# Moving one pair of weighted states per step from VectorE to ScalarE and GpSimd, in four of eight steps of a selective scan

## The chip, the cores and the metric

One core of a Trainium2 chip runs the whole program. The metric is device time in microseconds, from launch to end; the median of three runs is compared.

## The reference, cut to what is computed

A two-layer image model in float32 on an input of (2, 96, 48, 48). The part that matters here is layer 0's four-direction selective scan over E = 192 channels, N = 16 states and L = 2304 positions in each of K = 4 directions:

```python
dlt = jax.nn.softplus(dlt)                                   # (b, k, d, l)
dA  = dlt[..., None] * A_log[None, :, :, None, :]            # (b, k, d, l, n)
phi = jnp.exp(-jnp.cumsum(dA, axis=3))
dbx = dlt[..., None] * jnp.swapaxes(b, 2, 3)[:, :, None] * xs[..., None]
h   = phi * jnp.cumsum(dbx / (phi + 1e-12), axis=3)
y   = jnp.einsum('bkdln,bknl->bkdl', h, c) + Ds[None, :, :, None]
```

The cumulative sums run along l. The four directions are added up afterwards; a gate, a convolutional block, a spectral attention and a feed-forward block follow and are not touched.

## The kernel before

The program is a sequence of blocks: `front` (norm, projection, convolution), `scan`, `gate`, `conv_mlp`, `spectral_in`, `spectral`, `ffn`. Only `scan` is changed.

`scan` lays the four directions end to end along time and cuts them into 73 chunks of 127 positions (`ROWS`). Positions lie on partitions; a 128th row carries the state from one chunk to the next. A *step* j is one chunk of one image (two images, so 146 steps: image j % 2, chunk j // 2). Four chunks form a *group*, so a group is eight steps, and work that is done once per group falls on fixed places j mod 8.

In one step the engines share the work of 16 states x 192 channels as eight *pairs* p of two states:

- TensorE multiplies the running sums by A (`fill`, kind "z", line 480) into one of two PSUM banks `n_ps_z`; ScalarE takes exp of it (`decay`, line 588, six per step) to get `phi`, then a logarithm (`guard_log`, line 600, three) and another exp (`gain`, line 605, three) to get 1 / (phi + eps).
- VectorE's `drive` (line 809) multiplies that gain by b (a number per position, in `bc`) and by the input dt * x, which lies in PSUM (`n_ps_x`), and writes `xs`: one instruction per state, two per pair.
- TensorE's `triangle` (line 517) multiplies a pair of `xs` by a triangular matrix of ones, which is the cumulative sum along the 127 positions, into one of three PSUM banks `n_ps_s`. It waits until the pair three back has left its bank.
- VectorE's `weigh` (line 819) multiplies the sum in PSUM by `phi` and by C (again in `bc`) back into `xs`: one instruction per state, two per pair.
- GpSimd adds the eight weighted pairs up (`halve`, `add_half`, `add_quads`, lines 711, 715, 724); TensorE turns the result and adds the rest (`sum_states`, line 545), for two steps at once in every even step; ScalarE copies it (`copy_y`, line 634) and GpSimd adds it to `ysum` (lines 740, 751).

The engines' orders are written out by hand. VectorE alternates `weigh(j, p)` and `drive(j + 1, p)` for p = 0 to 7. TensorE runs two triangles ahead of VectorE (`LEAD = 2`) and puts z products between them for steps j + 2 and j + 3. ScalarE works two steps ahead: four decays, a log, a decay, a log, a decay, a gain, a log and two gains of step j + 2. Once per group come, at fixed places: the projection on TensorE (kind "dbc", line 490, place 4) with its copy on ScalarE (line 617), the softplus on ScalarE with two table loads (lines 576 and 579, place 5), three running sums on VectorE (line 831, place 6), their splitting on GpSimd (lines 692 to 701, places 7 and 0), and the copy of b and C to `bc` (`copy_bc`, line 626, place 1). At three borders between directions GpSimd also builds a block-diagonal matrix `ad` (`spread`, line 667) after steps 10, 46 and 82, and z products of a border chunk are cut into bands.

Of the kernel before, what the change touches and what calls it, by code (L numbers as in the profile page):

```python
# [22 lines left out]
ALU = mybir.AluOpType  # L23
ACT = mybir.ActivationFunctionType
AX = mybir.AxisListType

B, C, H, W = 2, 96, 48, 48
# [61 lines left out]
ROWS = 127  # L89
BEGIN = [k * ((L // ROWS) * ROWS + 32) for k in range(K)]  # L90
NCH = -(-(BEGIN[-1] + L) // ROWS)
GCH = 4
# [22 lines left out]
NT = len(TERMS) * DE  # L115
DBC = B * R + 2 * B * N
PR, ZR, LEAD = 4, 3, 2
AHEAD = 4


# [194 lines left out]
def scan(nc, d, s):  # L315

    with ExitStack() as ctx:
# [30 lines left out]
            Count(sem("n_half_step")), sem("n_quad_done"))  # L348
        xg_in, zc_out, wdt_in = sem("n_xg_in"), sem("n_zc_out"), [sem(f"n_wdt_in{i}") for i in range(2)]
        z_in = [sem(f"n_z_in{i}") for i in range(ZR)]  # L350
        border_in = s.border_in
        block = ctx.enter_context(nc.Block())

# [20 lines left out]
        due = lambda s_, lead: group_at.get(s_ + lead)  # L374
        FROM, UNTIL = -12, STEPS + 1
        DBC_LEAD, DT_LEAD, CUM_LEAD, PART_LEAD, BC_LEAD = 12, 11, 10, 9, 7

        def bank_items(s_):

# [86 lines left out]
        def _(pe):  # L466
# [40 lines left out]
            def triangle(j, p):  # L507
                i = 8 * j + p
                pe.wait_ge(x_done, i + 1)
                if i >= 3:  # L510
                    pe.wait_ge(w_done, i - 2)
                n = ROWS if chunk_of(j) == 0 else ROWS + 1
                tri = s.tri
                if chunk_of(j) in borders:
                    pe.wait_ge(border_in, 16 * (borders.index(chunk_of(j)) + 1))
                    tri = s.border
                nc.tensor.matmul(ps_s[0:ROWS + 1, i % 3, 0:2 * E], tri[0:n, :],  # L517
                                 xs[0:n, j % B, p * 2 * E:(p + 1) * 2 * E], start=True, stop=True).then_inc(tri_mm, 1)
# [46 lines left out]
        @block.scalar  # L565
        def _(act):
            act.preload_act_table_set("natural_log_exp_and_others")

            def softplus(g):
                if g:  # L570
                    act.wait_ge(dtx_done, g)
                    act.wait_ge(parts_done, 3 * g)
                for u in range(TILES):
                    act.wait_ge(dt_mm, TILES * g + u + 1)
                    for k, _, n, at_ in runs_of[g]:
                        ins = nc.scalar.activation(dt[:, u, at_:at_ + n], ps_z[:, at["dt", g, u] % 2, at_:at_ + n], ACT.Softplus,  # L576
                                                   bias=s.evec[:, 1 if u == 1 else 0, EV_DT + k:EV_DT + k + 1])
                    ins.then_inc(soft, 1)
                act.preload_act_table_set("natural_log_exp_and_others")

            def decay(j, q):
                act.wait_ge(z_mm, ZQ * j + q + 1)
                if q == 0 and j >= PR:
                    act.wait_ge(w_done, 8 * (j - PR + 1))
                if q == 0 and j == 0:
                    act.wait_ge(s.xi_stored, 16 * TILES)
                    act.wait_ge(dtx_done, 1)
                nc.scalar.activation(phi[0:ROWS + 1, j % PR, q * BANK:(q + 1) * BANK],  # L588
                                     ps_z[0:ROWS + 1, at["z", j, q] % 2, :], ACT.Exp, scale=-1.0).then_inc(phi_done, 1)

            wide = lambda h: slice(h * 2 * BANK, (h + 1) * 2 * BANK)

            def guard_log(j, h):
                act.wait_ge(phi_done, ZQ * j + 2 * h + 2)
                if h == 0:
                    if j >= 2:
                        act.wait_ge(x_done, 8 * (j - 1))
                    else:
                        act.wait_ge(s.turned_stored, 16 * TILES)
                nc.scalar.activation(gs[0:ROWS, j % 2, wide(h)], phi[0:ROWS, j % PR, wide(h)], ACT.Ln,  # L600
                                     bias=s.eps[0:ROWS, 1:2]).then_inc(log_done, 1)

            def gain(j, h):
                act.wait_ge(log_done, 3 * j + h + 1)
                nc.scalar.activation(gs[0:ROWS, j % 2, wide(h)], gs[0:ROWS, j % 2, wide(h)], ACT.Exp,  # L605
                                     scale=-1.0).then_inc(g_done, 1)

            def copy_dbc(g):
                act.wait_ge(dbc_mm, g + 1)
                if g:  # L610
                    act.wait_ge(dt_mm, TILES * g)
                    act.wait_ge(bc_mm, g)
                for at_, n in gaps_of[g]:
                    link(act, pads, nc.scalar.activation(dbc[:, at_:at_ + n], s.ident[0:DBC, 0:n], ACT.Copy, scale=0.0))
                for k, _, n, at_ in runs_of[g]:
                    src = ps_z[0:DBC, at["dbc", g, 0] % 2, at_:at_ + n]
                    ins = nc.scalar.activation(dbc[:, at_:at_ + n], src[:, ::-1] if k % 2 else src, ACT.Copy)
                ins.then_inc(dbc_copied, 1)

            def copy_bc(g):  # L620
                n = held[g] // ROWS
                act.wait_ge(bc_mm, g + 1)
                act.wait_ge(set_up, 2)
                if g >= 2:
                    act.wait_ge(w_done, 8 * first[g - 1])
                nc.scalar.activation(bc[0:ROWS, g % 2, 0:n, :],
                                     ps_z[0:ROWS, at["bc", g, 0] % 2, 0:n * 64].rearrange("p (c m) -> p c m", m=64),
                                     ACT.Copy).then_inc(bc_copied, 1)

            def copy_y(ci):  # L630
                act.wait_ge(y_mm, ci + 1)
                if ci:
                    act.wait_ge(y_added, ci)
                nc.scalar.activation(stage[:, :], ps_y[:, 0:TILES * ROWS], ACT.Copy).then_inc(y_copied, 1)

            for s_ in range(FROM, UNTIL):
                j = s_ + 2
                if real(j):
                    for q in range(4):
                        decay(j, q)  # L640
                    guard_log(j, 0)
                    decay(j, 4)
                    guard_log(j, 1)
                    decay(j, 5)
                    gain(j, 0)
                    guard_log(j, 2)
                    gain(j, 1)
                    gain(j, 2)
                if s_ % 2 == 0 and real(s_ - 2):
                    copy_y((s_ - 2) // 2)  # L650
                if (g := due(s_, DBC_LEAD)) is not None:
                    copy_dbc(g)
                if (g := due(s_, BC_LEAD)) is not None:
                    copy_bc(g)
                if (g := due(s_, DT_LEAD)) is not None:
                    softplus(g)

        @block.gpsimd
        def _(pool):
# [37 lines left out]
            def split_rest(g):  # L697
# [3 lines left out]
                p_.tensor_tensor(parts[:, 2, :, cols], dt[:, :, cols], parts[:, 1, :, cols],  # L701
                                 ALU.subtract).then_inc(parts_done, 1)

            def halve(j, i):
                if j and i == 0:
                    pool.wait_ge(quad_done, j)
                if i >= 2:
                    pool.wait_ge(half_step.sem, half_step.n)
                pool.wait_ge(w_done, 8 * j + 2 * i + 2)
                x = xs[0:ROWS, j % B, i * 4 * E:(i + 1) * 4 * E]  # L710
                p_.tensor_tensor(half[:, min(i, 1), :], x[:, 0:2 * E], x[:, 2 * E:4 * E], ALU.add).then_inc(halved, 1)  # L711

            def add_half(j, i):
                pool.wait_ge(halved, 4 * j + i + 1)
                half_step.inc(p_.tensor_tensor(half[:, 0, :], half[:, 0, :], half[:, 1, :], ALU.add))  # L715
# [45 lines left out]
            for s_ in range(FROM, UNTIL):  # L761
                if real(s_):
                    halve(s_, 0)
                    halve(s_, 1)
                    add_half(s_, 1)
                    halve(s_, 2)
                    add_half(s_, 2)
                    halve(s_, 3)
                    add_quads(s_)
# [20 lines left out]
        def _(dve):  # L790
# [22 lines left out]

            def weigh(j, p):
                i = 8 * j + p
                dve.wait_ge(tri_mm, i + 1)
                for h in range(2):
                    n = 2 * p + h
                    ins = v_.scalar_tensor_tensor(by_gd(xs[0:ROWS + 1, j % B, n * E:(n + 1) * E]),  # L819
                                                  by_state(phi[0:ROWS + 1, j % PR, :], n), scalar(j, ROWS + 1, 1, n),  # L820
                                                  by_gd(ps_s[0:ROWS + 1, i % 3, h * E:(h + 1) * E]), ALU.mult, ALU.mult)
                ins.then_inc(w_done, 1)
# [942 lines left out]
class State:  # L1765
# [5 lines left out]
    def sem(self, name):  # L1771
        return self.ctx.enter_context(self.nc.semaphore(name))
# [164 lines left out]
```

## Time and profile before

| what | us |
|---|---|
| median of three runs (2429.61 to 2430.39) | 2430.09 |
| the profiled execution | 2428.44 |
| its span, first to last instruction | 2426.6 |
| busy in it: TensorE / VectorE / ScalarE / GpSimd | 2086.6 / 1996.5 / 1727.6 / 1445.1 |

The profile is of one execution. Busy time is the time in which an engine has at least one instruction under way; the rows name an instruction by its line in the kernel, with the tile that it writes, an arrow, and the tiles that it reads. In brackets at the end of a row stands how long the engine had been idle and what ended that.

### The profile page before, as it was taken

To read this page: it belongs to the slowest core of one execution; us is meant where nothing else is said; L and a number is where in the kernel's file an instruction comes from. 1 tells how busy PE (TensorE), PEld (TensorE's weight loads), DVE (VectorE), ACT (ScalarE), POOL (GpSimd) and SP (SyncE) were. 2 spreads that over 40 slices of the span, in tenths; PEclk is the share of its full clock that TensorE was granted. 3 is DMA by queue.
4 is the path that set the end of the run, shared out by engine and by line. 5 is a ranking of instruction groups with operands and counts; after the bars stand their busy time and mean duration, and the time that the engine had idled before them with its cause. 6 is when DMAs were issued, how large, how long until landed. Compare 5 with 4: busy or idle time off the path is not lost. (4 is left out here: it accounts for less than half of the span.)

```text
span 2426.6 us, 31211 instructions
## 1 busy us (share of the span) xinstructions
PE 2086.6 (86%) x8844; PEld 1227.7 (51%) x8844; DVE 1996.5 (82%) x5164; ACT 1727.6 (71%) x2341; POOL 1445.1 (60%) x1324
## 2 busy tenths in 40 slices
PE   6578988989888888989889898898898895799996
PEld 3234544544444444445445444444454552499982
DVE  7379999998998999999999989999994597733337
ACT  2288888888888888888888888888992542233346
POOL 3566986876877877879868868778776000000001
PEclk9779999999999999999989999999999997799996
DMA  2331221221211211212212212112112100103011
GB/s 70 130 72 38 49 57 25 57 57 25 61 42 38 61 44 38 59 37 50 57 22 60 57 25 60 42 39 51 34 23 54 30 0 2 37 1 81 1 46 34
DMA packets 221584, 107.16 MB, mean 44 GB/s; under 512 B 187733, under 2 KB 217485, under 8 KB 219978
## 3 DMA queue, kind: packets, MB, share of 16 engines
q1 hardware_dynamic: 221138, 104.52, 17.5%
q8 instruction: 76, 1.25, 0.2%
q14 instruction: 90, 0.74, 0.1%
q0 software_dynamic: 112, 0.53, 0.1%
q10 hardware_dynamic: 168, 0.12, 0.0%
HBM read 74.90 MB, written 30.21 MB: 43 GB/s over the span
## 5 line engine op out<-in xcount | busy, mean ns | idle before, releaser
L517 PE MATMUL n_ps_s<-s_u,s_tri 128*128 128x384 f32 (+1 forms) x2240 | 989.7, 530 | 152.8 <-DVE s_u L819 150.6
L819 DVE SCALAR_TENSOR_TENSOR s_u<-s_phi,n_bc,n_ps_s 128x192 f32<-128x192 f32 x2336 | 846.8, 401 | 91.3 <-PE n_ps_s L517 91.3
L809 DVE SCALAR_TENSOR_TENSOR s_u<-s_u,n_bc,n_ps_x 127x192 f32<-127x192 f32 x2336 | 847.5, 401 | 10.7 <-ACT s_u L605 4.8
L711 POOL TENSOR_TENSOR n_half<-s_u 127x384 f32<-127x384 f32 x584 | 581.1, 1001 | 260.4 <-DVE s_u L819 246.9
L588 ACT ACTIVATE s_phi<-n_ps_z 128x512 f32<-128x512 f32 x876 | 508.8, 595 | 153.5 <-PE n_ps_z L480 151.7
L517 PEld LDWEIGHTS n_ps_s<-s_u,s_tri 128*128 128x128 f32 (+1 forms) x2240 | 354.2, 196 | 397.6 <-issue 212.7
L600 ACT ACTIVATE s_u<-s_phi,s_eps 127x1024 f32<-127x1024 f32 x438 | 501.5, 1145 | 0.0
L605 ACT ACTIVATE s_u<-s_u 127x1024 f32<-127x1024 f32 x438 | 447.0, 1057 | 0.0
L480 PE MATMUL n_ps_z<-n_ad,n_z 96*128 96x256 bf16 (+3 forms) x1848 | 355.9, 288 | 35.6 <-ACT s_phi L588 17.8
L480 PEld LDWEIGHTS n_ps_z<-n_ad,n_z 96*128 96x128 bf16 (+3 forms) x1848 | 172.4, 102 | 369.0 <-issue 188.0
L715 POOL TENSOR_TENSOR n_half<-n_half 127x384 f32<-127x384 f32 x292 | 316.3, 1083 | 22.9
L1722 POOL TENSOR_TENSOR s_x<-s_x,q_y 96x512 f32<-96x512 f32 x9 | 10.5, 1166 | 348.8 <-ACT q_y L1715 348.8
L545 PEld LDWEIGHTS n_ps_y<-s_ident,n_quad 127*128 127x128 f32 x1168 | 143.4, 194 | 26.3 <-POOL n_quad L724 7.8
L724 POOL TENSOR_TENSOR n_quad<-n_half 127x384 f32<-127x384 f32 x146 | 145.8, 999 | 11.5
L545 PE MATMUL n_ps_y<-s_ident,n_quad 127*128 127x127 f32 x1168 | 144.3, 277 | 6.0 <-POOL n_quad L724 6.0
L1563 ACT ACTIVATE p_v<-p_ps 96x384 f32<-96x384 f32 x48 | 41.7, 870 | 123.9 <-PE p_ps L1484 80.1
L1578 DVE COPY p_v<-p_ps 96x384 f32<-96x384 f32 x48 | 41.2, 858 | 88.9 <-PE p_ps L1484 44.8
L498 PE MATMUL n_ps_z<-n_dbc,s_wdt 12*128 12x508 f32 (+7 forms) x132 | 70.5, 653 | 26.2 <-ACT n_dt L576 24.8
L681 POOL TENSOR_TENSOR s_low<-n_dt,n_xg 128x1524 f32<-128x1524 f32 (+7 forms) x21 | 58.5, 2788 | 50.5 <-ACT n_dt L576 49.9
L1341 POOL MEMSET a_xn<- 1x4608 f32 x1 | 3.9, 3932 | 138.8 <-POOLq L1010 138.8
L831 DVE TENSOR_TENSOR_SCAN n_dt<-n_dt,n_cum_last 128x508 f32<-128x508 f32 (+4 forms) x54 | 69.8, 1296 | 18.9 <-POOL s_low L681 18.9
L1484 PE MATMUL p_ps<-s_f,s_hri 96*96 96x192 f32 x384 | 65.1, 335 | 10.3 <-PEq L1315 10.3
(206 smaller groups left out, 2377.8 us busy)
## 6 DMA issues: line engine op xcount, KB each, us to landing
n_z<-zc_scratch SPq DMA_DIRECT2D x876, 47.6 KB, 2.5
zc_scratch<-n_parts SPq DMA_DIRECT2D x54, 381.0 KB, 3.1
n_xg<-xi_scratch SPq DMA_DIRECT2D x14, 762.0 KB, 4.5
s_tw<-in_tw SPq DMA_DIRECT2D x8, 648.0 KB, 5.0
xi_scratch<-s_phi SPq DMA_DIRECT2D x3, 1152.0 KB, 4.2
xi_scratch<-s_u SPq DMA_DIRECT2D x3, 1152.0 KB, 8.2
p_ti<-in_ti SPq DMA_DIRECT2D x8, 432.0 KB, 3.9
s_low<-in_x SPq DMA_DIRECT2D x2, 864.0 KB, 8.7
```

What stands on the lines that cost most here:

```text
L480: mm = nc.tensor.matmul(ps_z[r0:r1, i % 2, h * N * DE:(h + 1) * N * DE], zt[:, a % ZR, pos, r0:r1], ad[:, k % 2, gd, :], start=True, stop= ...
L498: mm = nc.tensor.matmul(ps_z[:, i % 2, at_:at_ + n], s.wdt[:, k % 2, q, :], dbc[0:B * R, at_:at_ + n], start=True, stop=True)
L517: nc.tensor.matmul(ps_s[0:ROWS + 1, i % 3, 0:2 * E], tri[0:n, :], xs[0:n, j % B, p * 2 * E:(p + 1) * 2 * E], start=True, stop=True).then_i ...
L545: mm = nc.tensor.matmul(ps_y[:, t * ROWS:(t + 1) * ROWS], src, unit, start=(a == 0), stop=(a == len(srcs) - 1))
L588: nc.scalar.activation(phi[0:ROWS + 1, j % PR, q * BANK:(q + 1) * BANK], ps_z[0:ROWS + 1, at["z", j, q] % 2, :], ACT.Exp, scale=-1.0).then ...
L600: nc.scalar.activation(gs[0:ROWS, j % 2, wide(h)], phi[0:ROWS, j % PR, wide(h)], ACT.Ln, bias=s.eps[0:ROWS, 1:2]).then_inc(log_done, 1)
L605: nc.scalar.activation(gs[0:ROWS, j % 2, wide(h)], gs[0:ROWS, j % 2, wide(h)], ACT.Exp, scale=-1.0).then_inc(g_done, 1)
L711: p_.tensor_tensor(half[:, min(i, 1), :], x[:, 0:2 * E], x[:, 2 * E:4 * E], ALU.add).then_inc(halved, 1)
L715: half_step.inc(p_.tensor_tensor(half[:, 0, :], half[:, 0, :], half[:, 1, :], ALU.add))
L724: p_.tensor_tensor(quad[:, j % B, :, lo:lo + E], two(0), two(1), ALU.add).then_inc(quad_done, 1)
L809: ins = v_.scalar_tensor_tensor(by_gd(xs[0:ROWS, j % B, n * E:(n + 1) * E]), by_state(gs[0:ROWS, j % 2, :], n), scalar(j, ROWS, 0, n), by_ ...
L819: ins = v_.scalar_tensor_tensor(by_gd(xs[0:ROWS + 1, j % B, n * E:(n + 1) * E]), by_state(phi[0:ROWS + 1, j % PR, :], n), scalar(j, ROWS + ...
```

## The change

A pair p = 4 (states 8 and 9) of the steps at places 1, 2, 3 and 4 of each group is no longer weighed by VectorE. ScalarE copies its sums out of PSUM times C (`scale_states`, two copies with a scale per partition, all 128 rows, behind the sixth decay), and GpSimd multiplies the pair by `phi` in place (`weigh_states`, one instruction of 127 rows x 384). Two semaphores, `scaled` and `weighed`, take the place of `w_done` for that pair: the triangle that reuses its bank waits for `scaled`, GpSimd's third `halve` for `weighed`; other counts of `w_done` are corrected by `by_dve`.

```diff
+ACT_PAIR, ACT_STEPS = 4, (1, 2, 3, 4)
...
+        shared = lambda j: j % (B * GCH) in ACT_STEPS
+        shared_to = [sum(shared(i) for i in range(j)) for j in range(STEPS + 1)]
+        by_dve = lambda pairs: pairs - shared_to[pairs // 8] - (pairs % 8 > ACT_PAIR and shared(pairs // 8))
...
             def triangle(j, p):
                 i = 8 * j + p
                 pe.wait_ge(x_done, i + 1)
-                if i >= 3:
-                    pe.wait_ge(w_done, i - 2)
+                if i >= 3 and (i - 3) % 8 == ACT_PAIR and shared((i - 3) // 8):
+                    pe.wait_ge(scaled, shared_to[(i - 3) // 8 + 1])
+                elif i >= 3:
+                    pe.wait_ge(w_done, by_dve(i - 2))
...
+            def scale_states(j):
+                i = 8 * j + ACT_PAIR
+                act.wait_ge(tri_mm, i + 1)
+                for h in range(2):
+                    n = 2 * ACT_PAIR + h
+                    col = j % B * 2 * N + N + n
+                    ins = nc.scalar.activation(xs[0:ROWS + 1, j % B, n * E:(n + 1) * E],
+                                               ps_s[0:ROWS + 1, i % 3, h * E:(h + 1) * E], ACT.Copy,
+                                               scale=bc[0:ROWS + 1, group_of(j) % 2, chunk_of(j) % GCH, col:col + 1])
+                ins.then_inc(scaled, 1)
...
                     decay(j, 5)
+                    if real(s_) and shared(s_):
+                        scale_states(s_)
                     gain(j, 0)
...
+            def weigh_states(j):
+                pool.wait_ge(scaled, shared_to[j + 1])
+                pair = lambda ap: ap.rearrange("p (n g e) -> p n g e", n=2, e=DE)
+                n = 2 * ACT_PAIR
+                x = pair(xs[0:ROWS, j % B, n * E:(n + 2) * E])
+                state = phi[0:ROWS, j % PR, :].rearrange("p (g n e) -> p n g e", n=N, e=DE)[:, n:n + 2]
+                p_.tensor_tensor(x, x, state, ALU.mult).then_inc(weighed, 1)
...
                     add_half(s_, 1)
+                    if shared(s_):
+                        weigh_states(s_)
                     halve(s_, 2)
...
             def weigh(j, p):
                 i = 8 * j + p
+                if p == ACT_PAIR and shared(j):
+                    return
                 dve.wait_ge(tri_mm, i + 1)
```

The waits of `decay` on the reuse of `phi` and of `copy_bc` on the reuse of `bc` are widened in the same way, by `weighed` and `scaled`.

## Rows read from the trace of the kernel before

**Rows 1.** The page, part 1: busy time, share of the span, instructions.

```profile
PE 2086.6 (86%) x8844; PEld 1227.7 (51%) x8844; DVE 1996.5 (82%) x5164; ACT 1727.6 (71%) x2341; POOL 1445.1 (60%) x1324
```

**Rows 2.** The page, costliest groups: busy, mean ns, idle before, releaser.

```profile
L819 DVE SCALAR_TENSOR_TENSOR s_u<-s_phi,n_bc,n_ps_s 128x192 f32<-128x192 f32 x2336 | 846.8, 401 | 91.3 <-PE n_ps_s L517 91.3
```

**Rows 3.** Busy time by stretch: steps 73 (place 1), 76 (4), 78 (6).

```profile
core 0: us, PE busy (x) PEld busy (x) DVE busy (x) ACT busy (x) POOL busy (x), PEclk, DMA share, GB/s
1003.99:1014.39 10.40, 8.93 (x39) 4.56 (x37) 10.40 (x33) 9.04 (x12) 10.09 (x9) 1.00 0.18 62
...
1035.19:1045.60 10.41, 9.59 (x46) 5.83 (x45) 10.41 (x34) 8.99 (x13) 7.02 (x8) 1.00 0.15 29
...
1057.35:1076.56 19.21, 17.25 (x61) 8.55 (x59) 15.16 (x38) 15.96 (x21) 12.40 (x9) 0.73 0.08 17
```

**Rows 4.** Timeline of VectorE, steps 76 and 77: start, duration, instruction.

```profile
1040.39 0.72 DVE L819 SCALAR_TENSOR_TENSOR s_u<-s_phi,n_bc,n_ps_s 128x192 f32<-128x192 f32 x2
...
1049.54 0.74 DVE L819 SCALAR_TENSOR_TENSOR s_u<-s_phi,n_bc,n_ps_s 128x192 f32<-128x192 f32 x2 [1.27 <-PE n_ps_s L517]
```

**Rows 5.** Timeline of TensorE: step 76; then the y sums of steps 12 and 84.

```profile
1041.26 0.89 PE L517 MATMUL n_ps_s<-s_u,s_tri 128*128 128x384 f32 x2
1041.98 1.95 PE L545 MATMUL n_ps_y<-s_ident,n_quad 127*128 127x127 f32 x16
1043.77 1.46 PE L517 MATMUL n_ps_s<-s_u,s_tri 128*128 128x384 f32 x4
...
1048.69 0.81 PE L517 MATMUL n_ps_s<-s_u,s_tri 128*128 128x384 f32 x2
...
286.96 1.28 PE L545 MATMUL n_ps_y<-s_ident,n_quad 127*128 127x127 f32 x10
...
1135.45 2.05 PE L545 MATMUL n_ps_y<-s_ident,n_quad 127*128 127x127 f32 x16
```

**Rows 6.** Timeline of ScalarE, steps 73, 74 and 76.

```profile
1011.47 2.00 ACT L605 ACTIVATE s_u<-s_u 127x1024 f32<-127x1024 f32 x2
1014.41 0.38 ACT L626 ACTIVATE n_bc<-n_ps_z 127x256 f32<-127x256 f32 x1 [0.94 <-PE n_ps_z L503]
...
1020.07 0.59 ACT L588 ACTIVATE s_phi<-n_ps_z 128x512 f32<-128x512 f32 x1
...
1040.25 0.60 ACT L588 ACTIVATE s_phi<-n_ps_z 128x512 f32<-128x512 f32 x1
1040.73 1.06 ACT L605 ACTIVATE s_u<-s_u 127x1024 f32<-127x1024 f32 x1
```

**Rows 7.** Groups of ScalarE's instructions by shape, whole span.

```profile
L1123 ACT ACTIVATE c_xpad<-c_ps,c_aff 128x384 f32<-128x384 f32 x36 | 22.9, 670 | 14.1 <-PE c_ps L1066 12.1 <-DVE c_aff L1195 2.1
...
L193 ACT ACTIVATE f_xpad<-f_ps 128x384 f32<-128x384 f32 x18 | 8.9, 492 | 11.3 <-PE f_ps L253 11.3
...
L626 ACT ACTIVATE n_bc<-n_ps_z 127x256 f32<-127x256 f32 x18 | 6.9, 383 | 15.3 <-PE n_ps_z L503 15.3
```

**Rows 8.** Timeline of GpSimd, steps 73, 11, and 82 to 83.

```profile
1012.67 1.96 POOL L711 TENSOR_TENSOR n_half<-s_u 127x384 f32<-127x384 f32 x2
...
1019.03 1.00 POOL L724 TENSOR_TENSOR n_quad<-n_half 127x384 f32<-127x384 f32 x1
...
284.97 1.00 POOL L724 TENSOR_TENSOR n_quad<-n_half 127x384 f32<-127x384 f32 x1
...
1122.72 5.36 POOL L667 TENSOR_TENSOR n_ad<-s_a_part,s_eye 96x3072 bf16<-96x3072 bf16 x1
...
1134.39 1.00 POOL L724 TENSOR_TENSOR n_quad<-n_half 127x384 f32<-127x384 f32 x1
```

**Rows 9.** Timeline of VectorE and GpSimd, step 78: a running sum.

```profile
1068.16 1.27 DVE L831 TENSOR_TENSOR_SCAN n_dt<-n_dt,n_cum_last 128x508 f32<-128x508 f32 x1
1068.44 1.79 POOL L715 TENSOR_TENSOR n_half<-n_half 127x384 f32<-127x384 f32 x1
```

**Rows 10.** Timeline of TensorE, step 34, whose z products are in bands.

```profile
545.98 0.91 PE L517 MATMUL n_ps_s<-s_u,s_tri 128*128 128x384 f32 x2
...
547.71 0.91 PE L517 MATMUL n_ps_s<-s_u,s_tri 128*128 128x384 f32 x2
```

More of the change, by code:

```diff
@@ L350, in scan @@
         z_in = [sem(f"n_z_in{i}") for i in range(ZR)]
+        scaled, weighed = sem("n_scaled"), sem("n_weighed")
         border_in = s.border_in
@@ L583, in decay @@
                 if q == 0 and j >= PR:
-                    act.wait_ge(w_done, 8 * (j - PR + 1))
+                    act.wait_ge(w_done, by_dve(8 * (j - PR + 1)))
+                    if shared(j - PR):
+                        act.wait_ge(weighed, shared_to[j - PR + 1])
                 if q == 0 and j == 0:
@@ L624, in copy_bc @@
                 if g >= 2:
-                    act.wait_ge(w_done, 8 * first[g - 1])
+                    act.wait_ge(w_done, by_dve(8 * first[g - 1]))
+                    act.wait_ge(scaled, shared_to[first[g - 1]])
                 nc.scalar.activation(bc[0:ROWS, g % 2, 0:n, :],
@@ L648, in _ @@
                     gain(j, 2)
+                elif real(s_) and shared(s_):
+                    scale_states(s_)
                 if s_ % 2 == 0 and real(s_ - 2):
@@ L708, in halve @@
                     pool.wait_ge(half_step.sem, half_step.n)
-                pool.wait_ge(w_done, 8 * j + 2 * i + 2)
+                if i == ACT_PAIR // 2 and shared(j):
+                    pool.wait_ge(weighed, shared_to[j + 1])
+                pool.wait_ge(w_done, by_dve(8 * j + 2 * i + 2))
                 x = xs[0:ROWS, j % B, i * 4 * E:(i + 1) * 4 * E]
```

## The prediction

> **What bounds the kernel now.** I read the page first. VectorE (82% of the span) and TensorE (86%) look alike as averages [rows 1]; VectorE's `weigh` instruction (L819) alone fills 847 us, 2336 times, and its only notable idle time, 91 us, is waiting for TensorE's triangular product [rows 2]. Then the stretches of single scan steps (a step is one j; its place is j mod 8, because a group of 4 chunks times 2 images is 8 steps). In places 0 to 4 and 7 a step takes 10.40 us and VectorE is busy for all of it; ScalarE is busy for about 9 (places 1 and 4 are shown) [rows 3]. A step is 32 VectorE instructions, in pairs that follow each other every 0.65 us: 16 x 0.65 = 10.40. So in most steps VectorE is the bound, and a pair less is worth up to 0.65 us. Place 6 is different: 19.21 us for the same pairs, with VectorE idle for 4 us and TensorE's granted clock at 0.73 [rows 3]. There the chain runs through the group's set-up (projection on TensorE, softplus on ScalarE, running sums).
>
> That chain begins in place 4. Below, times in a step count from its first `weigh`, which in the step shown (place 4) is at 1035.19 [rows 3]. VectorE's pair for p=4 starts at 1040.39 [rows 4]; TensorE's triangle for p=7, which reuses the PSUM bank that this pair frees, starts at 1041.26, that is +6.07; then TensorE goes on without a wait of its own on VectorE: the y sum at 1041.98, two triangles at 1043.77, the group's projection, and the triangle for p=2 of the next step at 1048.69 [rows 5]. VectorE gets it at 1049.54, after a wait of 1.27 [rows 4]. From triangle 7 to that `weigh` is 8.28 us whatever VectorE does meanwhile.
>
> **The change, part by part.** *VectorE.* 73 of 146 steps lose one pair: 0.65 us each, 47 us if nothing else bound.
>
> *ScalarE.* It gains two copies of 128 x 192 from PSUM with a scale read per partition. The trace has no such instruction. A plain copy of 256 columns takes 383 ns and one of 384 takes 492, so 0.85 ns a column, and 192 columns 328; activations of 384 columns with both scale and bias read per partition take 670, so one such operand adds (670 - 492) / 2 = 89 [rows 7]. That makes 0.42 us. ScalarE starts an instruction about 0.11 before the one before has ended (the one of 0.59 at 1040.25 is followed at 1040.73) [rows 6], so a copy takes 0.31 of ScalarE's time and the two 0.62. Bounds: 0.44 for the two without the operand's price, 1.1 if each took the 670 of the nearest row whole; I take 0.62, since both parts of it are measured.
>
> They stand behind the sixth decay. That one starts at 1040.25, +5.06, the next slot is +5.54, and the second copy ends at +5.54 + 0.31 + 0.42 = 6.27 [rows 6]. Triangle 7 now waits for this and not for VectorE: it starts at about +6.35 instead of +6.07. Queued behind it on TensorE are the y sum (even steps only), the next step's triangles and in place 4 the projection.
>
> *Place by place.* Place 1 (odd, no y sum): triangle 7 is needed at +8.45, so 0.28 later costs nothing; 0.65 gained. Place 3: the same, 0.65 gained; ScalarE, which starts it some 0.2 late, ends its last gain at +10.35, and VectorE wants it at 9.75 + 0.65 = 10.40, so it just fits. Place 4: the y sum, the projection and the rest follow triangle 7 at a fixed 8.28, so the `weigh` of place 5 comes 0.28 later; VectorE's 0.65 only lengthens its wait there, from 1.3 to about 2.2. Lost: 0.28. Place 2: ScalarE's iteration in place 1 ended with the last gain at 1011.47 + 2.00 = 1013.47, +9.48, and the copy of `bc` followed at +10.42, held by TensorE [rows 3, 6]. With 0.62 more the gain ends at +10.1, and the copy can start at about +10.06: only 0.36 earlier than before, while VectorE's step is 0.65 shorter. The sixth decay in place 2 was at 1020.07, +5.68 [rows 6]; it moves to 5.68 + 10.40 - 0.36 - 9.75 = +5.97; triangle 7 starts at 5.97 + 1.21 + 0.08 = +7.26; the y sum 0.72 behind, triangles 1.79 later, VectorE 0.85 after that [rows 5]: the next step's first `weigh` is at +10.6, against 10.40 before. Lost: 0.2.
>
> A group's sum is 0.65 - 0.2 + 0.65 - 0.28 = 0.82 gained.
>
> *GpSimd.* One multiply of 127 x 384 per shared step. The trace has additions of this size at 1.00 us, one every 1.08 [rows 8]; bounds: nothing where GpSimd waits anyway, 1.79, which such an addition took while VectorE's running sum was under way [rows 9]. I take 1.08, since in places 1 to 4 no running sum runs. In place 1 GpSimd is far behind already (it starts that step's work at 1012.67, +8.68, after splitting the next group's sums), and ends it at 1020.03 [rows 8]. With 1.08 more that is 1021.1, +17.1, or +7.4 of a place 2 that begins 0.65 earlier; the y sum wants it at +7.26 + 0.72 = 7.98. Hidden, with 0.6 to spare; about 0.05 is lost in later groups, where GpSimd is half a microsecond later. Behind it on GpSimd queue the halving sums that VectorE's `drive` needs two steps on, all with over 1 us to spare by the same count.
>
> Three times GpSimd also makes the block-diagonal `ad`, 5.36 us [rows 8], and is then late through place 4. In the group at 1122.72 it works back to back to the end of place 3's sums at 1135.39, and the y sum starts at 1135.45 [rows 5, 8]: no slack, so three multiplies (places 1 to 3) put the chain of place 4 back by 3.24. In the group near 285 the sums end at 285.97 and the y sum starts at 286.96 [rows 5, 8]: 1.0 to spare, 2.2 lost. The third stands ahead of place 1; there place 2's loss grows to about 0.9, and the group comes out at 0.
>
> In two groups the steps at places 2 and 3 contain a border, each z product is cut in three, and TensorE is the bound: a triangle every 1.73 us (545.98 to 547.71) [rows 10] against VectorE's 1.30. VectorE's saving is worth nothing there, and ScalarE's extra 0.62 is on the way out of it; I take 1 us lost in each. The last group has no successor to set up: 4 x 0.65 = 2.6 gained. Step 145's saving ends in GpSimd's tail: nothing.
>
> *Sum.* 17 groups with a successor, 12 of them ordinary: 12 x 0.82 = 9.8; borders -2; `ad` -3.2 - 2.2 + 0; the last group +2.6, and with roundings 5 us gained. Against the profiled execution, 2428.44 (span 2426.6), that is 2423.4; the median of the runs is 1.65 higher, so 2425.
>
> A rule speaks against such a move. The trace shows two sides: beside the running sum, whose two inputs both lie in SBUF, GpSimd's addition took 1.79 instead of 1.00 [rows 9], and beside `weigh` and `drive`, whose second input lies in PSUM, additions stay at 1.00 [rows 8]. The Trainium skill, "Perfetto Trace Analysis", section "Optimizing Scalar/DVE Operations", says that GpSimd and VectorE share an SBUF port and that moving work between the two may therefore not help. By that rule the multiply would be one of the blocked kind everywhere, which is rival 3 below; the rows of places 1 to 4 do not show it.
>
> **The rivals.** 1. *The full gain.* ScalarE's copies and triangle 7 are nowhere late: 73 x 0.65 = 47, so 2383. For it: VectorE is 100% busy in these steps. Against it: +6.27 is later than +6.07, and place 4's chain starts there.
>
> 2. *A larger part of it.* If the two copies cost 0.44, place 2 keeps its 0.65 or most of it and place 3 has room; place 4 still loses about 0.1. Then 3 x 0.65 - 0.1 = 1.85 in 12 groups is 22, with the odd groups' -6 and the last group's 2.6 that is 18: 2412.
>
> 3. *Slower through GpSimd.* The multiply takes 1.79 + 0.08 = 1.87. Place 2's y sum then waits for it: 7.4 + 0.8 = 8.2 against 7.98 in half the groups, 0.8 later in the other half; the two groups with `ad` lose another 0.8 x 3 each. In all 0.2 x 6 + 0.8 x 6 + 4.8 = 11 lost from my 5 gained: 2436. It decides from a multiply of about 1.35 on.
>
> 4. *Slower through ScalarE.* The copies take 1.1 together. Then ScalarE's step (9.0 busy [rows 3] + 1.1) is longer than VectorE's 9.75, and every shared step is ScalarE's: place 3 too gains nothing, places 2 and 4 lose about 0.7 each: -0.8 in 12 groups, and the odd ones: 2445.
>
> **How the numbers follow.** My sum 0.5, between 2421 and 2431; rival 2 0.22; rival 1 0.05; rival 3 0.13; rival 4 or a lower TensorE clock behind longer waits 0.10. About 0.2% (4.9 us) can be told from no change. My sum lies on that edge: half of its chance is faster, half the same; rival 3 lies half within. Faster 0.25 + 0.22 + 0.05 = 0.52, less 0.04 for a rival 2 that falls short: 0.48. Same 0.25 + 0.06 + 0.04 = 0.35. Slower 0.17. The range 2410 to 2438 leaves out rival 1, the lower end of rival 2 and rival 4.
>
> **What would show it.** Right: two ScalarE copies of 0.42 behind the sixth decay; a GpSimd multiply of 1.0; steps of place 1 and 3 at 9.75, of place 2 at about 10.6; VectorE's wait in place 5 at about 2.2. Wrong: place 4's `weigh` wait unchanged at 1.3 (rivals 1, 2); GpSimd's multiply over 1.35 (rival 3); VectorE waiting for ScalarE's gain at p=0 (rival 4).

## The result, and the profile after

The change made the kernel slower: median 2442.68 us of six runs (2439.40 to 2443.61) against 2429.19 (2425.67 to 2430.39), a ratio of 1.0055 with an interval of 1.0045 to 1.0064. Forecast were 2425 and a range of 2410 to 2438. The profiled execution took 2442.04, its span 2440.2, which is 13.6 more than before. Of the runs below, one of e9's ten took 10819.09 us and is left out of its numbers.

The page's part 1, and from its groups of instructions (with ScalarE's from the whole list) `weigh`, GpSimd's new multiply and ScalarE's new copies:

```profile
PE 2056.3 (84%) x8844; PEld 1230.3 (50%) x8844; DVE 1953.6 (80%) x5018; ACT 1772.1 (73%) x2487; POOL 1515.2 (62%) x1397
...
L859 DVE SCALAR_TENSOR_TENSOR s_u<-s_phi,n_bc,n_ps_s 128x192 f32<-128x192 f32 x2190 | 799.6, 406 | 129.1 <-PE n_ps_s L525 128.9
L736 POOL TENSOR_TENSOR s_u<-s_u,s_phi 127x384 f32<-127x384 f32 x73 | 73.4, 1005 | 6.2 <-ACT s_u L624 6.2
L624 ACT ACTIVATE s_u<-n_ps_s,n_bc 128x192 f32<-128x192 f32 x146 | 53.9, 431 | 3.6 <-PE n_ps_s L525 3.6
```

Against [rows 1, 2], VectorE's `weigh` has shed 47 us of work, and its idle time behind TensorE has grown by 38. The busy time of steps 73 to 78 (places 1 to 6), one row for each:

```profile
core 0: us, PE busy (x) PEld busy (x) DVE busy (x) ACT busy (x) POOL busy (x), PEclk, DMA share, GB/s
1009.26:1019.01 9.75, 8.72 (x39) 4.66 (x37) 9.75 (x32) 9.31 (x14) 9.43 (x9) 1.00 0.12 42
1019.01:1029.63 10.62, 8.72 (x47) 5.83 (x46) 9.83 (x31) 10.08 (x16) 10.02 (x11) 1.00 0.40 91
1029.63:1039.39 9.76, 8.45 (x39) 4.82 (x38) 9.76 (x31) 9.38 (x15) 9.23 (x12) 1.00 0.16 31
1039.39:1050.19 10.80, 8.64 (x44) 5.46 (x43) 9.92 (x31) 10.53 (x16) 10.06 (x11) 1.00 0.15 27
1050.19:1062.92 12.73, 11.59 (x42) 5.37 (x41) 10.49 (x32) 9.74 (x15) 9.38 (x12) 1.00 0.12 25
1062.92:1082.16 19.24, 17.44 (x61) 8.61 (x59) 15.18 (x37) 15.91 (x21) 12.44 (x9) 0.73 0.08 16
```

Before, these were 10.40 four times, 11.75 and 19.21 [rows 3]. Places 1 and 3 have gained what a pair is worth, place 2 has lost 0.22, and places 4 and 5 together have gone from 22.15 to 23.53. Place 6 is as it was, at the same granted clock of 0.73. So an ordinary group loses 0.3 to 0.4 in places 1 to 5, where 0.82 gained was forecast. Over the whole trace places 1 to 5 of 17 groups take 12.0 us more (918.1 to 930.1), places 6, 7 and 0 together 0.8 less, the first and the last steps 1.4 less, and what follows the first `weigh` of the last step 3.7 more. That last part lies between 591.7 and 598.5 in the traces of all the kernels below, without order, and is not put down to the change.

Where places 4 and 5 lose it, engine by engine (times in a step count from its first `weigh`, as in the prediction). VectorE's timeline, the waits at the start of places 3 and 4, and in place 5:

```profile
1029.63 0.74 DVE L859 SCALAR_TENSOR_TENSOR s_u<-s_phi,n_bc,n_ps_s 128x192 f32<-128x192 f32 x2 [0.79 <-PE n_ps_s L525]
...
1040.68 0.74 DVE L847 SCALAR_TENSOR_TENSOR s_u<-s_u,n_bc,n_ps_x 127x192 f32<-127x192 f32 x2 [0.56 <-issue]
...
1055.12 0.74 DVE L859 SCALAR_TENSOR_TENSOR s_u<-s_phi,n_bc,n_ps_s 128x192 f32<-128x192 f32 x2 [2.23 <-PE n_ps_s L525]
```

TensorE's timeline, triangle 7 and the y sum of place 2 and the first z products behind them, triangle 7 of place 3, a z product in place 4, triangle 7 and the y sum of place 4:

```profile
1026.28 0.88 PE L525 MATMUL n_ps_s<-s_u,s_tri 128*128 128x384 f32 x2 [1.22 <-DVE s_u L847]
1026.99 1.95 PE L553 MATMUL n_ps_y<-s_ident,n_quad 127*128 127x127 f32 x16
...
1030.07 0.60 PE L486 MATMUL n_ps_z<-n_ad,n_z 96*128 96x256 bf16 x4
...
1036.86 2.17 PE L525 MATMUL n_ps_s<-s_u,s_tri 128*128 128x384 f32 x6 [1.12 <-ACT s_u L624]
...
1041.13 0.39 PE L486 MATMUL n_ps_z<-n_ad,n_z 96*128 96x256 bf16 x2 [1.01 <-ACT s_phi L598]
...
1046.84 0.88 PE L525 MATMUL n_ps_s<-s_u,s_tri 128*128 128x384 f32 x2 [0.75 <-ACT s_u L624]
1047.56 1.95 PE L553 MATMUL n_ps_y<-s_ident,n_quad 127*128 127x127 f32 x16
```

ScalarE's timeline: the copy of y that ends its work of place 2, then the first decays, the fourth decay, the copies and the last two gains of place 3, then the fourth decay and the copies of place 4:

```profile
1029.88 0.51 ACT L656 ACTIVATE n_stage<-n_ps_y 128x381 f32<-128x381 f32 x1
1030.49 1.68 ACT L598 ACTIVATE s_phi<-n_ps_z 128x512 f32<-128x512 f32 x3
1032.45 0.60 ACT L598 ACTIVATE s_phi<-n_ps_z 128x512 f32<-128x512 f32 x1 [0.27 <-PE n_ps_z L486]
...
1035.98 0.74 ACT L624 ACTIVATE s_u<-n_ps_s,n_bc 128x192 f32<-128x192 f32 x2
...
1038.57 2.02 ACT L615 ACTIVATE s_u<-s_u 127x1024 f32<-127x1024 f32 x2
...
1042.43 0.60 ACT L598 ACTIVATE s_phi<-n_ps_z 128x512 f32<-128x512 f32 x1 [0.27 <-PE n_ps_z L486]
...
1045.95 0.74 ACT L624 ACTIVATE s_u<-n_ps_s,n_bc 128x192 f32<-128x192 f32 x2
```

And before, the y sum of place 2 (step 74) on TensorE, and the fourth decay of place 3 (step 75) on ScalarE, each from its own timeline:

```profile
1021.18 1.95 PE L545 MATMUL n_ps_y<-s_ident,n_quad 127*128 127x127 f32 x16
```

```profile
1026.80 0.60 ACT L588 ACTIVATE s_phi<-n_ps_z 128x512 f32<-128x512 f32 x1 [0.33 <-PE n_ps_z L480]
```

Read in order: triangle 7 of place 2 is held to 1026.28, +7.27, by ScalarE's copies (what the row names as releaser had long been done). The y sum behind it starts at +7.98, before at +6.79 (1021.18 - 1014.39). All that TensorE issues behind it is later: the next z product starts 3.08 behind the y sum, as it did before, and the decay that needs it 0.42 behind that, at 1030.49, +0.86. ScalarE is late by itself as well: its copy of y starts at 1029.88, and where nothing holds the next decay it follows 0.36 later (e11 below), which would be 1030.24, +0.61. Of these two paths to the first decay of place 3, TensorE's is the later one by 0.25. In the kernel before, that decay was at -0.01. The fourth decay of place 3 is so at +2.82 instead of +2.01. ScalarE's two copies take 0.74, and its last gain ends at 1040.59, +10.96. VectorE wants that gain at its first `drive` of place 4 and waits 0.56. ScalarE's decays in place 4 are late too, TensorE's z product waits 1.01 for one to leave its bank, the copies end at +7.30, and triangle 7 of place 4, with the y sum and the projection of [rows 5] behind it, starts at +7.45, before at +6.07. From it to VectorE's `weigh` at 1055.12 it is 8.28, the same as before.

### The profile page after: what moved, and what is told of

The parts are those of the page before. It is cut to its first block and busy times, and to the rows that moved or that the text cites. A ratio compares the mean times of both kernels' runs of the same rounds, so it can differ in the third digit from the quotient of the medians.

```text
span 2440.2 us, 31301 instructions
## 1 busy us (share of the span) xinstructions
PE 2056.3 (84%) x8844; PEld 1230.3 (50%) x8844; DVE 1953.6 (80%) x5018; ACT 1772.1 (73%) x2487; POOL 1515.2 (62%) x1397
## 5 line engine op out<-in xcount | busy, mean ns | idle before, releaser
L525 PE MATMUL n_ps_s<-s_u,s_tri 128*128 128x384 f32 (+1 forms) x2240 | 976.6, 527 | 166.9 <-DVE s_u L859 111.2
L859 DVE SCALAR_TENSOR_TENSOR s_u<-s_phi,n_bc,n_ps_s 128x192 f32<-128x192 f32 x2190 | 799.6, 406 | 129.1 <-PE n_ps_s L525 128.9
L525 PEld LDWEIGHTS n_ps_s<-s_u,s_tri 128*128 128x128 f32 (+1 forms) x2240 | 359.9, 197 | 375.5 <-issue 207.8
L736 POOL TENSOR_TENSOR s_u<-s_u,s_phi 127x384 f32<-127x384 f32 x73 | 73.4, 1005 | 6.2 <-ACT s_u L624 6.2
```

The lines of the kernel that those rows point to most:

```text
L736: p_.tensor_tensor(x, x, state, ALU.mult).then_inc(weighed, 1)
```

## The experiments

Twelve kernels ran. Read from their traces, the table holds the lengths of steps 73 to 77 (places 1 to 5), their sum, the sum of the same places forty steps later (113 to 117), the y sum's start in place 2, the fourth decay's in place 3, the end of ScalarE's copies in place 4, and the ratio of the runs to those of the kernel before with its interval.

| kernel | places 1 to 5 | sum | 113 to 117 | y sum | decay | copies end | ratio |
|---|---|---|---|---|---|---|---|
| before | 10.40 10.40 10.40 10.40 11.75 | 53.36 | 53.36 | +6.79 | +2.01 | | 1 |
| the change | 9.75 10.62 9.76 10.80 12.73 | 53.66 | 53.72 | +7.98 | +2.82 | +7.30 | 1.0055 [1.0045, 1.0064] |
| e1: 1, 3 | 9.75 10.39 9.76 10.76 11.76 | 52.42 | 52.93 | +7.37 | +2.53 | | 0.9965 [0.9952, 0.9978] |
| e2: all, copies early | 9.75 10.11 10.08 10.36 12.20 | 52.50 | 52.76 | +7.37 | +3.10 | | 0.9980 [0.9970, 0.9990] |
| e3: wait alone | 10.40 10.73 10.40 10.40 12.44 | 54.37 | 54.36 | +8.10 | +2.82 | | 1.0102 [1.0085, 1.0120] |
| e4: copies alone | as before | 53.36 | 53.37 | +6.80 | +2.65 | | 1.0010 [1.0001, 1.0019] |
| e5: 1 | 9.75 10.40 10.41 10.40 11.75 | 52.71 | 52.98 | | +2.54 | | 0.9987 [0.9978, 0.9997] |
| e6: all, no multiply | 9.76 10.61 9.76 10.81 12.73 | 53.66 | 53.71 | +7.98 | +2.82 | +7.31 | 1.0039 [1.0024, 1.0054] |
| e8: 4 | 10.40 10.40 10.40 9.77 12.73 | 53.72 | 53.72 | | +2.01 | +6.28 | 1.0036 [1.0023, 1.0049] |
| e9: 3, 4 | 10.40 10.40 9.75 10.01 12.73 | 53.29 | 53.29 | | +2.01 | +6.51 | 1.0010 [0.9999, 1.0020] |
| e10: 1, 3, 4 | 9.75 10.40 9.75 10.50 12.73 | 53.13 | 53.65 | +7.36 | +2.51 | +7.00 | 1.0024 [1.0014, 1.0033] |
| e7: 1, 3, early | 9.75 10.40 9.75 10.75 11.76 | 52.42 | 52.97 | | +2.53 | | 0.9968 [0.9955, 0.9980] |
| e11: 1, 3, 4, no multiply | 9.75 10.40 9.75 10.17 12.73 | 52.80 | 52.85 | +6.80 | +2.18 | +6.67 | 0.9973 [0.9963, 0.9983] |
| e12: 1, 3, no multiply | 9.75 10.40 9.75 10.42 11.77 | 52.09 | 52.13 | +6.79 | +2.19 | | 0.9938 [0.9921, 0.9954] |

The first theory was that a wait and not work costs the time: triangle 7 held in the even places 2 and 4, which have the y sum behind it. The rivals were ScalarE's added work and GpSimd's.

**e1: only the odd places.**

```diff
-ACT_PAIR, ACT_STEPS = 4, (1, 2, 3, 4)
+ACT_PAIR, ACT_STEPS = 4, (1, 3)
```

> Only the odd places 1 and 3 are shared; places 2 and 4 are weighed by VectorE as before. Theory (late triangle): what costs is triangle 7 waiting for ScalarE's copies in front of TensorE's y sum and z products, in even places. Odd places have no y sum behind triangle 7, so each keeps its 0.65 us: 1.3 per ordinary group, 12 x 1.3 = 16, less about 3 in the two groups where GpSimd is late, so about 2416 (13 faster than before, 27 faster than the change). Rival A (ScalarE's extra work as such makes it the bound): half the work, half the loss: about 2436. Rival B (GpSimd's multiplies, or VectorE and GpSimd in each other's way): also half the loss, 2436.

Measured 2420.70, against 2428.66 before: half the moved work, and 22 us faster than the change. A group gains 0.94, not the 1.30 of two pairs, and in later groups 0.4. The timeline of TensorE shows what is in the way in place 2 (steps 74 and 90) though no pair was moved there:

```profile
1016.99 2.05 PE L553 MATMUL n_ps_y<-s_ident,n_quad 127*128 127x127 f32 x16 [0.41 <-POOL n_quad L760]
...
1205.79 2.05 PE L553 MATMUL n_ps_y<-s_ident,n_quad 127*128 127x127 f32 x16 [0.94 <-POOL n_quad L760]
```

The y sum waits for GpSimd's sums of place 1, which come later with the multiply and the shorter step: TensorE waits 0.41 for them, and later in the scan 0.94.

**e2: the copies ahead of the fifth decay,** in all four places.

```diff
                     guard_log(j, 0)
+                    if real(s_) and shared(s_):
+                        scale_states(s_)
                     decay(j, 4)
                     guard_log(j, 1)
                     decay(j, 5)
-                    if real(s_) and shared(s_):
-                        scale_states(s_)
```

> The same four places, but ScalarE's two copies stand behind the first logarithm instead of behind the sixth decay, some 2 us earlier in its queue; the work of every engine is the same as in the change. Theory (late triangle): triangle 7 is again held by VectorE (+6.07), place 4's wait in place 5 falls back from about 3 us to about 2, and the time goes to 2412 to 2420; ScalarE, whose iteration is as long as VectorE's, takes the rest. Rival A (ScalarE's work) and rival B (GpSimd): nothing of their cause is changed, 2443.

Measured 2423.41. With the same work in the same places, only two copies placed earlier turn 0.3 lost per group into 0.6 to 0.9 gained: place 2 falls to 10.11, place 5 to 12.20. It is 3 us above its range. In the early group VectorE now waits 0.24 and 0.51 for ScalarE's last gain at the start of places 3 and 4 (10.08 and 10.36); in the later group place 2 takes 10.65, its y sum held by GpSimd. ScalarE's fourth decay in place 3 is at +3.10, later than in the change, although the y sum is earlier: here ScalarE starts its first decay as soon as its own work of place 2 is done, and the lateness is its own.

**e3: the wait without the work.** The kernel before, with triangle 7 of places 1 to 4 also waiting for ScalarE's first gain.

```diff
                 if i >= 3:
                     pe.wait_ge(w_done, i - 2)
+                if p == 7 and j % 8 in (1, 2, 3, 4) and real(j + 2):
+                    pe.wait_ge(g_done, 3 * (j + 2) + 1)
```

> The kernel before, with no work moved: triangle 7 in places 1 to 4 waits in addition for ScalarE's first gain, which ends at +6.6 where ScalarE is in time. Theory (late triangle): the wait alone costs about 0.2 in place 2 and 0.6 in place 4, with the z products behind it some more: 0.8 or more in 17 groups, 13 us: 2442. Rivals A and B: no engine has more work, so 2429.

Measured 2454.13, 25 us slower with no work moved, more than either theory said. TensorE's timeline, triangle 7 and y sum of place 2 and triangle 7 of place 4:

```profile
1033.83 0.88 PE L519 MATMUL n_ps_s<-s_u,s_tri 128*128 128x384 f32 x2 [1.32 <-DVE s_u L821]
1034.55 1.95 PE L547 MATMUL n_ps_y<-s_ident,n_quad 127*128 127x127 f32 x16
...
1054.35 0.88 PE L519 MATMUL n_ps_s<-s_u,s_tri 128*128 128x384 f32 x2 [0.70 <-ACT s_u L607]
```

Held by 1.32 and 0.70 (the first by ScalarE's gain too; the `weigh` that the row names had long been done), they cost 0.33 in place 2 and 0.69 in place 5. The held triangle is shown to be a cause that suffices. ScalarE's timeline at the start of place 3 shows TensorE's path by itself, with no copies on ScalarE:

```profile
1038.05 1.68 ACT L590 ACTIVATE s_phi<-n_ps_z 128x512 f32<-128x512 f32 x3 [1.02 <-PE n_ps_z L480]
```

The first decay waits 1.02 for its z product and starts at +0.86, the fourth at +2.82, as in the change.

**e4: the work without the wait.** The kernel before, with two idle copies of 128 x 192 behind the sixth decay, which nobody waits for.

```diff
                     decay(j, 5)
+                    if real(s_) and s_ % 8 in (1, 2, 3, 4):
+                        for h in range(2):
+                            ins = nc.scalar.activation(spare[0:ROWS + 1, h, :], phi[0:ROWS + 1, j % PR, h * E:(h + 1) * E], ACT.Copy,
+                                                 scale=s.evec[:, 0, 9 + h:10 + h])
```

> The kernel before, with two copies of 128 x 192 (of a piece of phi, with a scale per partition, to a spare tile) added behind the sixth decay of ScalarE in places 1 to 4; nothing waits for them and VectorE still weighs everything. Theory (late triangle): ScalarE has 1.3 us to spare per step and the copies take 0.6 to 0.8: 2429, within 2. Rival A (ScalarE's work as such): 2436 to 2443.

Measured 2431.34, 1.001: next to nothing, with every step of the group as before. So ScalarE has room for the copies in a step of 10.40. It is late all the same: with the y sum on time (+6.80), the copies alone put its first decay of place 3 at +0.71 and its fourth at +2.65. Its last gain there ends at +10.86, and VectorE wants it at 11.05. With a step of 9.75 VectorE would want it at 10.40; that case is not tested here.

**e5, e8, e9: one place, or two.** `ACT_STEPS` is (1,), (4,) and (3, 4).

> Only place 1 is shared. Theory (late triangle, lateness carried on): place 1 keeps 0.65; place 2's triangle 7 waits for VectorE again; in the later groups place 2's y sum waits some 1 us for GpSimd, which leaves 0.4. About 7 us faster than before, 2422. Rival A (ScalarE's work) or rival B (GpSimd): a quarter of the change's loss, 3 us slower than before, 2432.

> Only place 4 is shared. Theory: VectorE's 0.65 is lost in its wait of place 5, and triangle 7 is 0.28 late in front of the group's chain: 0.3 in 17 groups, 5 us slower than before: 2433; places 4 and 5 together 22.4 instead of 22.15. Rival A and B: a quarter of the change's loss, 2432, but then as longer ScalarE or GpSimd work, not as this wait. If the full change's 1.39 in places 4 and 5 belongs to place 4 itself and not to lateness carried in: 1.4 in 17 groups, 2452.

> Places 3 and 4 are shared. Theory (lateness carried on from place 2 is what makes place 4 costly): ScalarE begins place 3 in time, ends it at +10.15, begins place 4 in time, and triangle 7 of place 4 is 0.28 late: 0.65 - 0.28 = 0.37 gained in an ordinary group, less some 3 in the two groups with GpSimd late: 2426, about the time before. If the lateness belongs to places 3 and 4 themselves, -0.64 + 1.39 = 0.75 is lost in 17 groups: 2441. Rival A (ScalarE's work): half the change's loss, 2436.

Measured 2425.91, 2437.05 and 2432.34, against 2428.48. Place 1 alone gains its 0.65 in the early groups and 0.38 in the later ones. Place 4 alone loses 0.36 per group, near the 0.28 of the prediction: triangle 7 starts at +6.42, 0.35 later than before.

```profile
1048.28 0.88 PE L525 MATMUL n_ps_s<-s_u,s_tri 128*128 128x384 f32 x2 [0.38 <-ACT s_u L624]
```

With place 3 moved too, places 4 and 5 take 22.74 instead of 22.51, because ScalarE now has 0.61 more to do in each of two shorter steps running, and its copies end 0.23 later. With the copies ScalarE needs 10.02 in place 3, from a first decay at +0.00 to the next at +0.27 of place 4, and VectorE's step is 9.75. e9 came out 6 us above the theory's 2426, nearer to the 2436 of rival A, ScalarE's work: an ordinary group gains 0.07 and not 0.37.

**e6: without GpSimd's multiply.** The semaphore that the multiply raised is raised without it.

```diff
-                p_.tensor_tensor(x, x, state, ALU.mult).then_inc(weighed, 1)
+                pool.sem_inc(weighed, 1)
```

> The change without GpSimd's multiply: the pair is left unmultiplied by phi, the semaphore is given by GpSimd's queue at once. Theory: an ordinary group is as long as in the change (places 1 to 5 in 53.95); only the groups in which GpSimd is late get back what it cost there, 1.9 and 3.0 and about 1: 2437, 6 less than the change. Rival B (GpSimd's multiply, or VectorE and GpSimd in each other's way, is the cause): 2429 or less.

Measured 2438.66. An ordinary group is the same to 0.01: where ScalarE holds the y sum of place 2 at +7.98, GpSimd is hidden. The two groups with `ad` of steps 10 and 82 change (55.58 to 53.70, 56.66 to 53.71), which shows that there it was the multiply; the third, of step 46, gains only 0.22.

**e10: without place 2.** `ACT_STEPS` is (1, 3, 4).

> The change with places 1, 3 and 4 only; place 2 is weighed by VectorE as before. Seen so far, in an ordinary group's places 1 to 5 together: place 1 alone gives 0.64, places 3 and 4 together give 0.07, all four lose 0.36. Theory (place 2's held triangle 7 is what makes places 3 and 4 late, through TensorE's order and ScalarE's decays): without place 2 the others add up, so 0.64 + 0.07 = 0.71 gained in the early ordinary groups, place 3 at 9.75, places 4 and 5 together at 22.7 to 23.0 instead of 23.53, and somewhat less in the later groups, where GpSimd is late in place 2: 2421 to 2426 against 2428.5. Rival (it is ScalarE's two copies in two steps in a row, 3 and 4, behind any gain in place 1): places 4 and 5 together at 23.3 or more and the group at 53.3 or more: 2431 or above.

Measured 2435.74, in the rival's range, and the first theory fell: place 2's own moved pair is not what makes places 3 and 4 late, or not alone. The rival's reason is not enough either: e9 has the same copies in places 3 and 4, and there places 4 and 5 take 22.74 and not 23.23. TensorE's timeline, the y sums of place 2 in steps 74 and 90:

```profile
1024.36 2.05 PE L553 MATMUL n_ps_y<-s_ident,n_quad 127*128 127x127 f32 x16 [0.39 <-POOL n_quad L760]
...
1214.00 2.05 PE L553 MATMUL n_ps_y<-s_ident,n_quad 127*128 127x127 f32 x16 [0.93 <-POOL n_quad L760]
```

They start at +7.36 and +7.88, held by GpSimd where in the change ScalarE held them. In the later groups the sum is 53.65 against 53.72: there place 2's moved pair adds next to nothing. ScalarE's timeline in place 3 of such a group (step 115):

```profile
1504.77 1.68 ACT L598 ACTIVATE s_phi<-n_ps_z 128x512 f32<-128x512 f32 x3 [0.70 <-PE n_ps_z L486]
```

ScalarE is idle for 0.70 until the z product behind the late y sum is there, and its first decay starts at +0.86, where it is in the change. The theory was mended to this: the lateness of place 2's y sum counts, whoever holds it.

**e7: e1 with the early copies of e2.**

> Places 1 and 3 only, with ScalarE's two copies put behind its first logarithm of the step, ahead of the fifth decay, so that triangle 7 is not held. Theory: place 1 as before the move (9.75); what limits places 3 and 4 is then ScalarE's own end (its last gain at +10.6), which the two copies set wherever they stand, so the group of places 1 to 5 stays near 52.4 in the early groups; in the later ones triangle 7 of place 3 no longer waits, which gives back up to 0.25 of the 0.5 lost there: 2416 to 2421, against 2420.7 for the same two places with late copies. Rival (the held triangle 7 is all that is left of the loss in place 4): each group gains the full 1.3, so 52.05 and about 2414. Rival (moved decays hold the z products and through them triangles): 2422 or above.

Measured 2421.94, step for step the same as e1, late groups too. What e1 lost was not its own held triangle.

**e11, e12: places 1, 3, 4 and 1, 3 without the multiply,** so that neither ScalarE nor GpSimd holds the y sum of place 2.

> Places 1, 3 and 4 without GpSimd's multiply (the pair stays unmultiplied by phi; left out of the computation). With the multiply this set took 2435.7, and the traces put place 2's y sum at +7.36 to +7.88, waiting for GpSimd's sums, against +6.79 in the kernel before; with all four places it was at +7.98, held by ScalarE. Theory (the late y sum of place 2 is what counts, whoever holds it): now neither holds it, it goes back to about +6.8, ScalarE's third decay in place 3 to +1.1, places 3 to 5 to 9.75, 10.0 and 12.73, an ordinary group's places 1 to 5 to 52.65 early and late in the scan alike, 0.7 gained in each, and the groups with the block-diagonal matrix lose less: 2415 to 2421 against 2429. Rival (place 1's shorter step alone makes ScalarE late in place 3, the y sum only goes along): 53.1 or more in an ordinary group, 2430 or above.

> Places 1 and 3 without GpSimd's multiply (the pair stays unmultiplied by phi; left out of the computation). With it these two places took 2420.7, 52.4 in an early ordinary group's places 1 to 5 and 52.95 in a late one. Theory: place 2's y sum is on time, so place 4 keeps 10.40 to 10.45 and the group is 52.05 to 52.1 throughout: 1.3 gained in each, 2403 to 2411. Rival (what place 4 lost there, 0.36 to 0.65, is ScalarE's two copies in place 3 alone): 52.4 or more, 2415 to 2421.

Measured 2422.37 and 2412.93, against 2428.16: by the ratios 12 and 7 us less than with the multiply (e10, e1), both 1 to 2 us above what the theory said and below what the rivals said; the sums of the table hold early and late. TensorE's timeline and then ScalarE's in e11, place 2 to 3:

```profile
1017.04 1.95 PE L553 MATMUL n_ps_y<-s_ident,n_quad 127*128 127x127 f32 x16
```

```profile
1019.55 1.06 ACT L615 ACTIVATE s_u<-s_u 127x1024 f32<-127x1024 f32 x1
1020.50 0.49 ACT L656 ACTIVATE n_stage<-n_ps_y 128x381 f32<-128x381 f32 x1
1020.86 1.69 ACT L598 ACTIVATE s_phi<-n_ps_z 128x512 f32<-128x512 f32 x3
1022.82 0.60 ACT L598 ACTIVATE s_phi<-n_ps_z 128x512 f32<-128x512 f32 x1 [0.27 <-PE n_ps_z L486]
```

The y sum is back at +6.80 and the fourth decay of place 3 at +2.18. The 0.17 left over against +2.01 is ScalarE's own: its instructions from the last gain to the third decay follow each other without a wait.

**The chain in numbers.** Through e9, e11, e10 and the change, the fourth decay of place 3 comes at +2.01, 2.18, 2.51, 2.82; the copies of place 4 end 4.48 to 4.50 after that figure in each, at +6.51, 6.67, 7.00, 7.30; and places 4 and 5 together take that end plus 16.23: 22.74, 22.90, 23.23, 23.53. So of the 1.38 that these two places lose in the group of step 73, 0.36 is place 4's own moved pair (e8), 0.23 place 3's (e9), 0.16 what ScalarE still carries over from place 1 (e11 against e9), 0.33 the y sum held by GpSimd (e10 against e11), and 0.30 what place 2's own moved pair adds to that, with its held triangle and ScalarE's two copies together (the change against e10). In later groups GpSimd's hold alone makes up the last two. No kernel here keeps the late copies of place 2 and frees its y sum, so how the 0.30 divides between those two is not shown.

## Why the prediction was wrong

The step that failed is place 3 in "Place by place", and with it place 4. The prediction had ScalarE start place 3 "some 0.2 late", end its last gain at +10.35 and "just fit", and so let triangle 7 of place 4 be 0.28 later. ScalarE started it 0.86 late, its last gain ended at +10.96, VectorE waited 0.56 for it, and triangle 7 of place 4 was 1.38 later. Two paths led there, and the 0.2 is too small for either.

The first is ScalarE's own queue, and the prediction's other figures already give it: the sixth decay of place 2 0.29 later (5.97 - 5.68), 0.62 of copies behind it, and place 2 only 0.2 longer make 0.71. The trace has about 0.61. The prediction took ScalarE to be busy for about 9 us of each step, from places 1 and 4; places 2 and 3 of the kernel before, in the same view as [rows 3], have 9.85 and 9.78 (in place 3 a part of that is work begun for place 4, 0.59 ahead of its start):

```profile
1014.39:1024.80 10.41, 9.92 (x53) 6.43 (x52) 10.41 (x34) 9.85 (x15) 9.71 (x11) 1.00 0.34 71
1024.80:1035.19 10.39, 8.97 (x35) 4.17 (x33) 10.39 (x33) 9.78 (x15) 9.13 (x12) 1.00 0.14 28
```

The second path is TensorE's queue. The y sum of place 2 had been forecast at its right time, +7.98, but it was followed only along VectorE's path, to the next `weigh`; TensorE's z products stand in the same queue behind it, and ScalarE waits for them. That alone puts the first decay of place 3 at +0.86 (e3, and e10 in its later groups). ScalarE could not make it up, since with the copies it needs 10.02 for place 3 (e9) and VectorE's step there is 9.75. So the lateness went on: from ScalarE and TensorE in place 2 to ScalarE in place 3, to its bank and triangle in place 4, and from there into the chain of [rows 5], which took 8.28 as before.

Point by point, forecast first:

- VectorE's pair 0.65; place 1 gains 0.65: right (9.75).
- ScalarE's two copies, 0.62 of its time: right. The row has them at 0.74 from start to end and 431 ns each, and the gain behind the sixth decay starts 0.61 later than the copies do (1025.39 to 1026.00). The Trainium skill, "ScalarE: Activation LUTs", section "What ACT_TABLE_LOAD costs", gives 186 ns plus 0.833 ns a column, and about 93 more for a pointer operand; an estimate from that for 192 columns is 439 ns, and the trace agrees with its 431.
- Place 2, 0.2 lost, triangle 7 at +7.26: right (10.62, +7.27). Place 3, 9.75 long: right in its length, and wrong in what it leaves behind.
- Place 4, 0.28 lost: 0.36 by itself (e8), 1.38 in its place in the row. The wait of place 5 was put at 2.2 and is 2.23, but this sign could not tell the two apart: triangle 7 and VectorE were late together.
- GpSimd's multiply 1.0, against rival 3's 1.79: right, 1005 ns as a mean of 73. By the rule on the shared port in the Trainium skill, "Perfetto Trace Analysis", section "Optimizing Scalar/DVE Operations", it could have been held up beside VectorE, and the trace shows nothing of it. Hidden in place 1: right for the change (its sums end at +7.3, the y sum starts at +7.98), and only because ScalarE held the y sum longer.
- The groups with `ad`: 2.2 and 3.2 lost forecast, 2.22 and 3.10 measured; the third 0 forecast, 1.07 measured. The two border groups 1 each: 1.06 and 1.09. The last group 2.6 gained: 0.8.
- The sum: 12 ordinary groups, 9.8 gained forecast; 3.5 lost measured. That is 13 of the 19 us between the forecast and the profiled runs.

Of the rivals, number 4's sign turned up (VectorE waiting for ScalarE's gain at p = 0) and a part of its cause: the copies took 0.62 and not 1.1, but what ScalarE needs for place 3 came out longer than VectorE's 9.75 all the same (10.02 in e9). The lower TensorE clock that stood beside it did not turn up: in the change's rows it is 1.00 in places 1 to 5 and 0.73 in place 6, as in [rows 3]. The fastest kernel here that computes everything is e1 (2420.70, 8 us below the kernel before); e12's further 7 us would need GpSimd's sums of place 1 to be on time with the multiply in them, which was not tried. What made the third `ad` group lose, and why the last group gained so little, was not followed further.

## What to carry to other kernels

When an operation on an in-order queue becomes late, follow every instruction behind it on that queue, and not only the one on the path that sets the end: here a late sum on TensorE starved ScalarE a step later. ScalarE, busy for 9.4 of 9.76 us and waiting for TensorE in part of the rest, handed lateness on and could not make it up, so shortening one engine's steps uses up the slack of the others; put the moved work where the steps on either side keep their length (places 1 and 3, not 1 to 4). Ask of a moved operation first who waits for its end: the copies with nobody waiting cost 0.1%, the wait without the copies 1.0%.

## What the runs showed that was not expected

Neither price of an instruction came as a surprise. What did is how exactly a delay is handed on: through four kernels, places 4 and 5 followed the fourth decay of place 3 one to one (0.17, 0.33 and 0.31 later there, 0.16, 0.33 and 0.30 longer here). In e4, where VectorE's steps kept their 10.40 and nobody waited for the copies, 0.64 at the same decay cost these places nothing.
